# Query, key and row blocks turned by products with the identity; bias and statistics of new tokens in the next turn

**Trace summary.** The page is one execution under the profiler, slowest core; times in us unless marked ns, Lnnn a source line. Parts: engine busy times, 40 slices in busy tenths (PEclk is TensorE's granted clock), DMA queues, the critical chain, the costliest instruction groups (busy, mean ns, idle before and its releaser), DMA issues. The chain is left out here.

```text
span 3769.7 us, 80213 instructions
## 1 busy us (share of the span) xinstructions
PE 3461.8 (92%) x28468; PEld 2486.8 (66%) x28468; DVE 2468.4 (65%) x4827; ACT 1713.6 (45%) x3390; POOL 1443.3 (38%) x1302
## 2 busy tenths in 40 slices
PE   6999999999999999999328999999999999999997
PEld 5777777777777777777224666666666566666665
DVE  4888888888887888888564555554444445355443
ACT  3555455545445545555103444444444444444443
POOL 0222222222222222222115555046655555555654
PEclk8888888888778887886559999999999999999999
DMA  2111111111111111100102222123232332323222
GB/s 82 40 40 51 42 52 41 42 51 40 49 44 40 53 40 53 40 29 25 62 0 92 70 70 70 60 59 64 39 62 38 61 61 39 62 38 62 41 40 30
DMA packets 166703, 186.18 MB, mean 49 GB/s; under 512 B 45263, under 2 KB 145711, under 8 KB 162319
## 3 DMA queue, kind: packets, MB, share of 16 engines
q1 hardware_dynamic: 95696, 123.03, 10.1%
q0 software_dynamic: 57472, 48.46, 8.7%
q10 hardware_dynamic: 13262, 10.65, 0.8%
HBM read 107.75 MB, written 67.85 MB: 47 GB/s over the span
## 5 line engine op out<-in xcount | busy, mean ns | idle before, releaser
L1261 DVE SCALAR_TENSOR_TENSOR ffn_hidden<-ffn_up,ffn_silu 128x490 f32<-128x490 f32 (+2 forms) x534 | 358.3, 672 | 804.8 <-ACT ffn_silu L1244 804.6
L674 POOL TENSOR_TENSOR weights<-weights,x_pair 128x400 f32<-128x400 f32 x384 | 395.1, 1029 | 886.4 <-DVE weights L538 733.7
L1244 ACT ACTIVATE ffn_silu<-ffn_gate 128x490 f32<-128x490 f32 (+2 forms) x534 | 310.5, 582 | 728.9 <-PE ffn_up L1212 728.9
L590 DVE RECIPROCAL recip<-x_product 128x200 f32<-128x200 f32 x384 | 535.0, 1393 | 0.0
L1229 PE MATMUL ffn_out<-ffn_w_hi,ffn_hidden_hi 128*126 128x192 f16 (+2 forms) x2124 | 523.2, 246 | 0.0
L1231 PE MATMUL ffn_out<-ffn_w_hi,ffn_hidden_lo 128*126 128x192 f16 (+2 forms) x2124 | 523.0, 246 | 0.0
L1230 PE MATMUL ffn_out<-ffn_w_lo,ffn_hidden_hi 128*126 128x192 f16 (+2 forms) x2124 | 522.9, 246 | 0.0
L1417 POOL DMA_INDIRECT out_rows<-done,kept x256 | 431.1, 1684 | 140.9 <-issue 84.5
L1407 POOL DMA_INDIRECT tokens<-dram_x,ids x256 | 276.8, 1081 | 386.0 <-issue 236.0
L725 PE MATMUL bank<-w_qkv,normed_t 96*128 96x192 f32 (+1 forms) x1024 | 352.6, 502 | 18.9 <-ACT normed_t L379 18.9
L1254 DVE TENSOR_TENSOR ffn_hidden_lo<-ffn_hidden,ffn_hidden_hi 128x490 f16<-128x490 f32 (+2 forms) x534 | 355.2, 665 | 8.7
(11 more groups left out here) (185 smaller groups left out, 7936.7 us busy)
## 6 DMA issues: line engine op xcount, KB each, us to landing
patches<-in_patches SPq DMA_DIRECT2D x32, 1176.0 KB, 5.2
ffn_raw<-in_w SPq DMA_DIRECT2D x18, 768.0 KB, 5.7
dram_x_t<-x_t SPq DMA_DIRECT2D x32, 392.0 KB, 2.8
x_t<-dram_x_t SPq DMA_DIRECT2D x24, 512.0 KB, 5.3
base<-dram_h SPq DMA_DIRECT2D x24, 384.0 KB, 4.2
out_rows<-sums ACTq DMA_DIRECT2D x24, 384.0 KB, 4.7
v_held<-v SPq DMA_DIRECT2D x64, 102.0 KB, 2.3
dram_h<-h SPq DMA_DIRECT2D x32, 192.0 KB
```

Of the source, the lines that this page charges most:

```text
L590: nc.vector.reciprocal(recip[:, n % 2], x_product[:, n % 2]).then_inc(inverted, 1)
L674: nc.gpsimd.tensor_tensor(weights[:, n % 4], weights[:, n % 4], x_pair[:, n % 4, ::-1], ALU.mult)\
L1244: nc.scalar.activation(T.silu[:, m % 2, 0:n], T.gate[m % 2][:, 0:n], ACT.Silu, scale=1.0 / (TOKEN_SCALE * WEIGHT_SCALE)).then_inc(T.silued, 1)
L1261: nc.vector.scalar_tensor_tensor(T.hidden[:, m % 2, 0:n], T.up[m % 2][:, 0:n], HIDDEN_SCALE / (TOKEN_SCALE * WEIGHT_SCALE), T.silu[:, m % ...
```

**Old kernel.**

| | before |
|---|---|
| time, median of 3 (us) | 3777.99 (3771.38 to 3780.36) |
| profiled execution: time, span (us) | 3771.49, 3769.7 |
| mean granted TensorE clock | 0.877 |
| busy, share of the span | PE 92%, VectorE 65%, ScalarE 45%, GpSimd 38% |

**Reference program.**

```python
h = einsum('bnd,de->bne', patches, W) + b                  # tokens
h = h + attention(layernorm(h))                            # q, k turned by rotary tables
#   scores  = q @ k.T / sqrt(16)
#   weights = where(tril, erf(scores) + 1, 0); y = weights @ v / max(sum, 1e-6)
#   return y @ Wproj.T
h = h + experts(layernorm(h))                              # top 2 of 8 with a capacity, and a shared one
```

**Patch.** The f32 blocks of `transposed` and the f16 blocks of `transpose_qk` are turned by `nc.tensor.matmul` with the identity where `nc.tensor.transpose` stood (`turn_near` and `turn_far` keep it). The result of a product lies in PSUM as f32, so a bank now holds one block of 392 queries or keys where it held two as f16, and 12 copies of 392 columns stand where 6 of 784 stood. On VectorE, bias and statistics of the unit's new tokens move from the end of step 11 to step 0 of the next turn, behind the first `multiply_x` there; GpSimd's `root` moves with them.

```diff
@@ -97,7 +97,7 @@
 
 
 LN1T, QK, VV, YT, PROJ, X2T, QKT, ROUTE, TOK = (
-    (0, 1), (2, 3, 4, 5), (6, 9), (7, 8), (10, 11), (13, 14), tuple(range(15, 21)), (22,), (12, 21))
+    (0, 1), (2, 3, 4, 5), (6, 9), (7, 8), (10, 11), (13, 14), tuple(range(15, 27)), (28,), (12, 27))
 NEXT = LN1T + QK + VV + QKT
 PREV = YT + PROJ + X2T + ROUTE
 TURNS = {
@@ -137,10 +137,17 @@
     return count + ((MIDS - 1) * jobs("mid") if KINDS.index(kind) > KINDS.index("mid") else 0)
 
 
+def tokens_filled(kind, u):
+
+
+    before = {"pro": "pre", "first": "pro"}.get(kind, "mid")
+    return fills(before, u - 1, TOK[-1])
+
+
 def token_root(u):
 
 
-    return u + 3 if isinstance(u, int) and u <= 0 else 2 * u + 3
+    return u + 2 if isinstance(u, int) and u <= 0 else 2 * u + 1
 
 
 def last_root(kind, u):
@@ -208,6 +215,11 @@
     return ap.to_broadcast(shape)
 
 
+def turned_by_product(nc, out, x, ident):
+
+    return nc.tensor.matmul(out, x, ident, start=True, stop=True)
+
+
 def turn_near(nc, out, rows, ident):
 
     return nc.tensor.transpose(out, rows[:, 0:128], ident)
@@ -224,11 +236,6 @@
 
     flat = qk.rearrange("p a x -> p (a x)")[:, a * NH * QW:(a + 1) * NH * QW]
     return flat.rearrange("p (h c d) -> p h c d", h=NH, d=HD)
-
-
-def halfwords(bank):
-
-    return bank[:].bitcast(F16)
 
 
 def attention(nc, dram):
@@ -382,9 +389,7 @@
 
                     pos = QKT[g]
                     act.wait_ge(full[pos % NB], fills(kind, u, pos))
-                    nc.scalar.copy(qk_t[prev][:, 2 * g * UT:(2 * g + 2) * UT].rearrange("p (g t) -> p g t", g=2),
-                                   halfwords(bank[pos % NB])[:, 0:2 * UT].rearrange("p (g t) -> p g t", g=2))\
-                      .then_inc(free[pos % NB], 1)
+                    nc.scalar.copy(qk_t[prev][:, g * UT:(g + 1) * UT], bank[pos % NB][:, 0:UT]).then_inc(free[pos % NB], 1)
 
                 def copy_scores(u, n, opens):
 
@@ -457,7 +462,7 @@
                         for k, pos in enumerate(X2T):
                             copy_out(pos, x2_t[prev][:, k * UT:(k + 1) * UT], 128)
                     if n == 10 and has_next:
-                        for g in range(6):
+                        for g in range(NH):
                             copy_out_qk(g)
                     if n == 11 and has_prev:
                         act.wait_ge(logits_out[prev], 16 * prior + 16)
@@ -580,6 +585,12 @@
                             multiply_x(u + 1, 0)
                         if n >= 1:
                             weigh(u, n - 1)
+                    if n == 0 and has_next:
+                        dve.wait_ge(free[TOK[-1] % NB], tokens_filled(kind, u))
+                        nc.vector.tensor_tensor(h_new[prev][:], h_new[prev][:], over(bias[:], [128, 4, D]), ALU.add)\
+                          .then_inc(biased, 1)
+                        dve.wait_ge(biased, u + 2)
+                        spread_of(0, h_new[prev])
                     if n == 0 and has_prev:
                         weigh(u - 1, PAIRS - 1)
                     if pairs:
@@ -593,7 +604,7 @@
                     if n == 0 and has_prev:
                         floor(u - 1, PAIRS - 1)
                     if n == 0 and has_next:
-                        norm(0, token_root(u - 1), h_new[prev], normed, normed_ready)
+                        norm(0, token_root(u), h_new[prev], normed, normed_ready)
                     if n == 1 and has_prev:
                         outputs(u - 1, 1)
                     if n in (3, 4) and has_next:
@@ -634,12 +645,6 @@
                         norm(1, last_root(kind, u), h2[prev], x2[prev], x2_ready)
                     if n == 10 and pairs:
                         outputs(u, 0)
-                    if n == 11 and has_tokens:
-                        dve.wait_ge(free[TOK[-1] % NB], fills(kind, u, TOK[-1]))
-                        nc.vector.tensor_tensor(h_new[slot][:], h_new[slot][:], over(bias[:], [128, 4, D]), ALU.add)\
-                          .then_inc(biased, 1)
-                        dve.wait_ge(biased, u + 3)
-                        spread_of(0, h_new[slot])
                 if kind == "pro":
                     multiply_x(u + 1, 0)
 
@@ -677,10 +682,10 @@
             def turn(kind, u, prior, slot):
                 pairs, has_next, has_prev, has_tokens = parts_of(kind)
                 for n in range(PAIRS):
+                    if n == 0 and has_next:
+                        root(0, token_root(u))
                     if pairs:
                         cross(u, n, kind == "first" and n == 0)
-                    if n == 11 and has_tokens:
-                        root(0, token_root(u))
                     if n == 5 and has_prev:
                         root(1, last_root(kind, u))
 
@@ -715,8 +720,8 @@
                     for k, pos in enumerate(jobs):
                         out = room(pos)
                         for t, (at, rows) in enumerate(zip(TILE_AT, TILE_ROWS)):
-                            last = nc.tensor.transpose(out[0:KD, at:at + rows], src[0:rows, t, k * KD:(k + 1) * KD],
-                                                       ident[0:rows, 0:rows])
+                            last = turned_by_product(nc, out[0:KD, at:at + rows], src[0:rows, t, k * KD:(k + 1) * KD],
+                                                     ident[0:rows, 0:rows])
                         last.then_inc(full[pos % NB], 1)
 
                 def product(out, lhs, t, rhs, width):
@@ -728,13 +733,10 @@
                 def transpose_qk(g):
 
                     pos = QKT[g]
-                    out = halfwords(room(pos))
-                    for i in range(2):
-                        for t, (to, rows) in enumerate(zip(TILE_AT, TILE_ROWS)):
-                            at = (2 * g + i) * 2 * QW
-                            src = qk[0:rows, t].rearrange("p a x -> p (a x)")[:, at:at + 2 * QW]
-                            last = nc.tensor.transpose(out[:, i * UT + to:i * UT + to + rows], src,
-                                                       ident16[0:rows, 0:rows])
+                    out = room(pos)
+                    for t, (to, rows) in enumerate(zip(TILE_AT, TILE_ROWS)):
+                        src = qk[0:rows, t].rearrange("p a x -> p (a x)")[:, g * 2 * QW:(g + 1) * 2 * QW]
+                        last = turned_by_product(nc, out[:, to:to + rows], src, ident16[0:rows, 0:rows])
                     last.then_inc(full[pos % NB], 1)
 
                 def tokens(n):
```

**Estimate beforehand.** TensorE and its clock were taken to bound the attention; 4.5 us saved less 3.4 added gives 1.1 us in each of 31 turns, 34 us in all: 3745 us, range 3655 to 3860.

**After the run.** Slower: a run takes 5.1% more time than it did.

| | before | after |
|---|---|---|
| time, median of 10 (us) | 3769.49 (3751.75 to 3800.54) | 3962.91 (3958.45 to 3971.02) |
| ratio, 95% interval | 1 | 1.0507 (1.0473 to 1.0541) |
| profiled execution: time, span (us) | 3771.49, 3769.7 | 3960.97, 3959.2 |
| mean granted TensorE clock | 0.877 | 0.854 |
| one turn, mean of 25 (us) | 55.2 | 61.1 |

The account below looks back on a forecast made before the run.

Parts of the forecast that it names:

- 4.5 us saved: Attention, each turn: some 2.5 us from no clock fall while queries and keys are turned, about 2 us at step 3.
- 3.4 us added: Attention, each turn: 1.8 us for token products, 0.6 for twelve copies, 1.0 for bias and norm coming later on VectorE.
- the first fall goes: While queries and keys are turned: no drop to half clock if products count as work; some 2.5 us saved a turn.
- products at step 3 may bring the clock back sooner: After the clock falls in the scores-and-sums steps, products at step 3 end the half clock earlier: about 2 us, an estimate.
- the row blocks: Token blocks turned by products: 1.4 us longer at half clock, 0.7 at full, two sets a turn, summed as 1.8.
- The twelve copies: Query and key copies, twelve of near 0.49 us for six: 0.9 us added, less 0.3 for an earlier first one.
- The late VectorE block: Bias behind a product awaiting a score copy: last weights and norm about 2 us later, half reaching TensorE, 1.0 us.
- The other side: Attention clock falls anyway because activity is too thin: 3.4 us a turn lost, near 3885 us; slower overall given 0.38.

**Why the prediction was wrong.**

It forecast 3745 us, 1.1 us less in each of 31 turns: 4.5 us saved by a higher clock, 3.4 us added by work and waits. Measured were 3963 us and 6.0 us more in a turn (61.1 for 55.2).

**Main cause.** The granted clock in the attention went down, 0.82 to 0.78, where it was to go up, and TensorE has more to do. In a turn it spends some 27 us at half clock, where it spent 20. Turn times clock, the time of a turn as if all of it ran at full clock, is 45.3 us before and 47.7 after. At the old clock the added 2.4 us would make a turn 3.0 us longer (47.7 / 0.82 = 58.2 for 55.2), and the lower clock makes it 2.9 us longer again, up to 61.1. So by this estimate about half of the 193 us is added work and waits and half is the clock. The split is rough: two turns of the kernel before with the same instructions come to 45.8 us (clock high) and 43.9 us (clock low) in the same measure, so the share of the work may be somewhat larger. That the clock can cost this much is shown by these turns, 53.9 us in the one and 60.5 in the other with the same idle time of TensorE in the stretch that differs most. The move of bias and statistics on VectorE alone shows it too: the kernel took 3956 us, 170 us more, of which TensorE's wait for VectorE's weights was 53.5 us, and in every one of 25 turns the half clock lasted 20.5 us where it mostly lasted 10.2.

**Step "the first fall goes, if ordinary products count where transposes do not": missed.** The first fall is the one while queries and keys are turned, in step 10. This is the step that turned the sign. With the whole change the stretch at half clock still lasted 10.2 us, as before. With queries and keys turned by products alone the clock still fell to 0.50 while they were turned, and the kernel was 82 us slower; with transposes in the same twelve banks it was 92 us slower, the same within the intervals. With the f32 blocks of rows by products alone it was 142 us slower, with the same blocks transposed twice 124 us, again within the intervals. The Trainium skill ("TensorE: Matmul & The Clock Gate", Part 4: PE-mode transpose) says that the transpose mode "doesn't count as PE-busy the same way". By that rule the first of each pair of runs should have been the faster; no such gain is seen here, and the measurement decides.

**Step "products at step 3 may bring the clock back sooner, about 2 us": missed, the other way.** The second fall comes in the steps that hold only scores and sums, ahead of step 3, in which the normalised rows are turned. In the usual turns of before this half clock lasted 10.2 us. With the whole change it mostly lasted 13.6 us, and with the move alone, or with the move and the query and key part, 20.5. The traces go with how long after the fall the first copy of step 3 comes. It was 4.5 to 5.3 us in the turns of before whose half clock lasted 10.2 us, and 5.5 and 5.6 us in the two where it lasted 20.5. It was 5.8 us or more wherever the move was made, and of 25 turns of each such kernel none had it over in 10.2 us. It is no clean rule: with the row products alone both lengths occur at 4.5 us. With the move, the long stretch was 20.5 us with transposes and mostly 13.6 with products, yet the whole change was no faster for it (1.0507, and 1.0487 with the rows left as transposes). That is likely the longer time and not the kind: with the rows transposed twice, the two turns whose copy came 6.5 us after the fall had 13.6 us, and single transposes at 6.5 us had 20.5.

**Step "3.4 us added": near in size, its terms not.** The estimate above gives 3.0 us, or somewhat more. Of the single terms, the row blocks were put at 1.4 us more at half clock and 0.7 at full, which is 2.1 and not the 1.8 that went into the sum; measured were 3.26 us for 1.54 in step 3 and 1.79 for 1.34 in step 4, 2.2 us. The twelve copies took 6.29 us for 4.99, 1.3 us more where 0.9 was forecast (0.6 with 0.3 taken off for an earlier first copy, which no run shows): each is 0.49 us long, but at half clock they start 0.54 us apart, so two banks did not keep ScalarE copying without a gap. The late VectorE block brought TensorE 33 us of waits in the whole run, 1.1 us a turn, where 1.0 was forecast.

**The times of the falls were read a little off.** The prediction has the clock fall at 1039.8 us, return at 1049.4 and fall again at 1056.8, as if the lower level were zero. With half as the lower level the same rows give 1039.5, 1049.8 and 1056.6. The first stretch is then 10.2 us and not 9.6, which changes the forecast gain by some 0.2 us and not its sign.

**The other side was seen, its time was not.** The prediction named as its rival that the clock falls all the same, and put it at 3.4 us a turn lost, near 3885 us. That is the added work alone, with next to nothing for a clock lower than before. But every part that shifts or lengthens the stages changes when the clock comes back. That is also why the parts do not add: alone, the move, the row products and the query and key products cost 170, 142 and 82 us, together 193. And taking one away gave nearly nothing back: without the move the kernel was 189 us slower than before, without the row products 183.

What stays open is the rule by which a given turn gets the short or the long stretch; the start of step 3 after the fall goes with it in the traces, but was not varied by itself. The reason that the rival named, too thin an activity of TensorE, was not tested either. It may hold for the fall while queries and keys are turned, where TensorE was busy 0.80 to 0.84 of a microsecond, but the second fall came with TensorE busy 1.00 in each of the six microseconds ahead of it, before the change as after it.

**What to carry to other kernels.**

Where TensorE bounds the time and its clock falls and returns in every turn, price a change at both of its levels (here 1.2 and 2.4 GHz), and widen the range by the difference between a turn with the clock back early and one with it back late, which the trace of the kernel before may already hold side by side. Before counting on a kind of instruction to hold the clock, try it with the same time of the other kind. Of a change in several parts, run each alone and each left out: here the sum of the parts was twice the whole, and undoing one part would have led to wrongly acquitting it.

**What the runs showed of the hardware.**

- The clock falls to half while TensorE is busy: in the kernel after it fell at 1045.1 us, in steps that hold only small products for scores and sums, and each of the seven microseconds ahead of the fall has TensorE busy 1.00.
- One instruction stream took 53.9 and 60.5 us in turns of a single execution, at clocks of 0.79 and 1.00 in its first two parts in the one, 0.54 and 0.92 in the other.
- A f32 block turned by a product leaves two records for each one of a transpose and takes about twice as long at half clock: two blocks 3.26 us for 1.54. With f16 blocks the kernels with products and with transposes have the same 80741 instructions.
- Six copies from PSUM of 784 f16 columns took 4.99 us, twelve of 392 f32 columns 6.29, twelve of 392 f16 columns 6.1.
